# Splitting a block of 64x64 matmuls in a gated linear attention and feed-forward layer, and loading its first feed-forward weights one by one

**Profiler page.** How to read it: one execution, slowest core, us unless ns; L and a number is a source line. 1 busy time by engine, 2 the same in 40 slices (tenths; PEclk the granted TensorE clock), 3 DMA queues, 4 the chain that set the end, 5 groups by cost and what they waited for, 6 DMA issues and landing times.

```text
span 827.5 us, 16910 instructions; the slowest of 8 cores (820.1 to 827.5 us)
## 1 busy us (share of the span) xinstructions
PE 806.7 (97%) x5838; PEld 383.3 (46%) x5838; DVE 546.3 (66%) x786; ACT 294.6 (36%) x525; POOL 165.9 (20%) x148
## 2 busy tenths in 40 slices
PE   7799999999999999989999999999999999999998
PEld 3364445445554454434444444444444444444443
DVE  4434764764587547647545888888998899544565
ACT  1671358337733662236452233334333330000000
POOL 4100031122222220503211132322222122111110
PEclk9899999999999999989999999999999999999999
DMA  9999631576667639798626046677333016344543
GB/s 173 198 194 163 148 99 27 131 135 133 125 146 140 108 72 213 166 182 157 147 86 115 13 81 123 122 147 154 77 65 70 21 41 243 125 137 161 178 155 108
DMA packets 105267, 105.02 MB, mean 127 GB/s; under 512 B 66912, under 2 KB 79456, under 8 KB 104672
## 3 DMA queue, kind: packets, MB, share of 16 engines
q1 hardware_dynamic: 94432, 72.24, 36.2%
q0 software_dynamic: 10752, 31.70, 22.4%
HBM read 91.69 MB, written 25.69 MB: 142 GB/s over the span
## 4 chain that ended last, share of the span: by engine, by line
PE 94%; DMA 4%; issue 1%; DVE 0%; POOL 0%; ACT 0%; DVEq 0%; SPq 0%; ACTq 0%; POOLq 0%
PE p L809 26%; PE p L853 18%; PE p L659 14%; PE p L766 9%; PE p L571 8%; PE p L646 8%; PE p L746 7%; DMA s_wg<-wgT 3%; DMA s_yT<-s_y 1%; PE p L691 1%; PE p L728 1%; PE p L635 1%; PE p L708 1%; PE p L674 0%; PE p L731 0%
## 5 line engine op out<-in xcount | busy, mean ns | idle before, releaser
L809 PE MATMUL p<-s_x2T,s_wl 128*128 128x512 bf16 x576 | 130.4, 379 | 0.2 <-DVE s_hff L1030 0.2
L809 PE MATMUL p<-s_xm,s_wl 128*128 128x512 bf16 x432 | 99.1, 379 | 0.0
L809 PEld LDWEIGHTS p<-s_x2T,s_wl 128*128 128x128 bf16 x576 | 56.3, 98 | 68.3 <-issue 0.6
L766 PE MATMUL p<-s_x2T,s_wgu 128*128 128x512 bf16 x384 | 84.1, 379 | 0.2 <-issue 0.2
L1549 POOL TENSOR_TENSOR s_xr<-s_xr,s_bw 128x1024 f32<-128x1024 f32 x16 | 34.0, 2125 | 229.1 <-DMA s_xr<-xs 228.9
L571 PE MATMUL p<-s_wg,s_xT 128*128 128x512 bf16 x288 | 72.0, 397 | 5.6 <-DMA s_wg<-wgT 5.5
L1574 POOL TENSOR_TENSOR s_tc<-s_t,s_tc 128x1024 f32<-128x1024 f32 x18 | 43.0, 2392 | 169.5 <-ACT s_tc L1312 169.5
L646 PE MATMUL p<-s_wv,s_xT 128*128 128x512 bf16 x288 | 66.2, 379 | 0.0
L809 PEld LDWEIGHTS p<-s_xm,s_wl 128*128 128x128 bf16 x432 | 42.3, 98 | 51.0
L659 PE MATMUL p<-s_xT,s_wk 128*128 128x512 bf16 (+1 forms) x320 | 64.6, 358 | 0.0
L746 PE MATMUL p<-s_wo,s_yT 128*128 128x512 bf16 x256 | 60.6, 392 | 3.6 <-DMA s_yT<-s_y 3.6
(11 more groups left out here) (122 smaller groups left out, 1212.9 us busy)
## 6 DMA issues: line engine op xcount, KB each, us to landing
s_wl<-wli POOLq DMA_DIRECT2D x18, 512.0 KB, 7.3
s_xr<-xs SPq DMA_DIRECT2D x16, 512.0 KB, 4.7
x2d<-s_xr SPq DMA_DIRECT2D x16, 512.0 KB, 4.8
s_r<-x2d SPq DMA_DIRECT2D x32, 256.0 KB, 3.0
out<-s_r SPq DMA_DIRECT2D x32, 256.0 KB, 3.1
s_x<-xs SPq DMA_DIRECT2D x14, 512.0 KB, 5.3
s_b<-wdi POOLq DMA_DIRECT2D x8, 768.0 KB, 10.6
s_hl<-hsp SPq DMA_DIRECT2D x4, 1536.0 KB, 9.1
```

What stands on the lines that cost most here:

```text
L766: mm = t.matmul(p_ring[b][:], s_wgu[wgu_of(hc)[0]][:, at_w + TILE * j:at_w + TILE * (j + 1)], s_x2T[t4][:, 512 * j:512 * (j + 1)], start=( ...
L809: mm = t.matmul(p_ring[b][:], s_wl[u % 2][:, at_w + TILE * i:at_w + TILE * (i + 1)], rhs[:, 512 * i:512 * (i + 1)], start=(i == 0 and m no ...
```

**Old kernel.**

| What | Value |
|---|---|
| Time, median of 3 runs | 829.51 us |
| Time of the profiled execution | 829.03 us |
| Span of the profiled execution, slowest core (core 1) | 827.5 us |
| Spans of cores 0 to 7 | 820.8, 827.5, 821.3, 823.6, 820.8, 827.3, 822.9, 820.1 us |
| TensorE (PE) busy | 806.7 us, 97% of the span |
| VectorE, ScalarE, GpSimd busy | 66%, 36%, 20% |
| HBM traffic | 142 GB/s over the span |

**Task.**

```python
x = x + attn(layernorm(x), Wq, Wk, Wv, Wg, Wo, gamma, beta)   # x: (1, 16384, 1024)
x = x + ffn(layernorm(x), w_gate, w_up, w_down)               # hidden 3072

# attn: 16 heads of 64
q, k, v = x @ Wq.T, x @ Wk.T, x @ Wv.T
a = sigmoid(x @ Wg.T)
def step(h, inp):
    h = a_t[..., None] * h + k_t[..., None] * v_t[..., None, :]
    y_t = einsum('bhd,bhde->bhe', q_t, h)
y = layernorm(y) * gamma + beta
return y @ Wo.T

# ffn: weights are integers times 1/127
h = silu(x @ wg.T) * (x @ wu.T)
return h @ wd.T
```

**Change tried.** Before, window w had one block of 64x64 matmuls: B of w, then QK and ST of w+1. Now B of w stands at the start of the window, and QK and ST of w+1 stand half a period later, with projections between. A new step "ready" ahead of each part takes all waits of that part, those on its PSUM banks and the one on the bank of the step behind it. The six first weight blocks (wgu) were issued two at a time at the start of windows 11, 12 and 13; they are now issued one behind the window's y step and one behind its C step, each after a wait on that window's key transfer. The x2t rows are issued later (two in 11, two in 12, four in 13), and the hidden blocks are taken in another order, so that the weights 4 and 5 come later.

```diff
-    early = [(hc, t4) for t4 in range(3) for hc in range(F_EARLY)]
+    early = [(hc, t4) for t4 in range(2) for hc in range(4)] + [(hc, t4) for hc in (4, 5) for t4 in range(2)]
+    early += [(hc, 2) for hc in range(F_EARLY)]
...
-    weights = {11: (0, 1), 12: (2, 3), 13: (4, 5)}
-    rows = {11: (0, 1, 2, 3), 12: (4, 5), 13: (6, 7), 14: (8, 9)}
+    weights = {11: 0, 12: 2, 13: 4}
+    rows = {11: (0, 1), 12: (2, 3), 13: (4, 5, 6, 7), 14: (8, 9)}
...
-        if w >= 2:
-            out.append(("B", w))
-        if w + 1 < NW:
-            out += [("QK", w + 1), ("ST", w + 1)]
-        out += [("wgu", hc) for hc in weights.get(w, ())]
+        if w == 1:
+            out += [("ready", "A", 2), ("QK", 2), ("ST", 2)]
...
+        out += [("ready", "B", w), ("B", w)]
         if 4 <= w + 2 < NW:
             out.append(("kt", w + 2))
         out += [("x2t", r) for r in rows.get(w, ())]
...
         out += take(queue, 2)
         out.append(("ry", w))
         if w >= 3:
             out.append(("n2", w - 1))
+        if w in weights:
+            out.append(("wgu", weights[w], w))
         if 4 <= w + 1 < NW:
             out.append(("xr", w + 1))
         out += take(queue, 2)
+        if w + 1 < NW:
+            out += [("ready", "A", w + 1), ("QK", w + 1), ("ST", w + 1)]
...
         out += [("C", w), ("ln2", w)]
+        if w in weights:
+            out.append(("wgu", weights[w] + 1, w))
...
+            if kind == "ready":
+
+                w = st[2]
+                if st[1] == "B":
+                    t.wait_ge(g_vs, 2 * (w - 1))
+                    t.wait_ge(v_mask, 2 * (w - 1))
+                    t.wait_ge(v_h, 2 * w + 1)
+                    for hp in range(2):
+                        hold(("B", w, hp))
+                else:
+                    t.wait_ge(v_k, 8 * (group_of(w) + 1))
+                    t.wait_ge(v_q, 8 * group_of(w))
+                    for par in range(2):
+                        hold(("QK", w, par))
+                    state_inputs(w)
+                    for par in range(2):
+                        hold(("ST", w, par))
+                after = next(s for s in steps[at:] if s[0] in RING and s[0] not in ("B", "QK", "ST"))
+                hold((*after, 0))
...
             elif kind == "wgu":
-                hc = st[1]
+                hc, w = st[1:]
                 slot = wgu_of(hc)[0]
+                g_.wait_ge(kt_in[w % 2], 16 * ((w + 2) // 2 - NKT // 2 + 1))
```

More of the change, by code:

```diff
@@ L138, in order @@
                          (("F", hc, t4, "g"), ("F", hc, t4, "u"), ("es", hc, t4))[:3 if t4 < 2 else 2]]
-        if w >= 2:
-            out.append(("B", w))
-        if w + 1 < NW:
-            out += [("QK", w + 1), ("ST", w + 1)]
-        out += [("wgu", hc) for hc in weights.get(w, ())]
+        if w == 1:
+            out += [("ready", "A", 2), ("QK", 2), ("ST", 2)]
+            for _ in range(4):
+                out += [("wm", means.pop(0)), ("wm", means.pop(0))] + take(queue, 2)
+            continue
+        out += [("ready", "B", w), ("B", w)]
         if 4 <= w + 2 < NW:
@@ L146, in order @@
         out += [("x2t", r) for r in rows.get(w, ())]
[L147 to L150, removed]
         out += take(queue, 2)
@@ L559, in tensor_program, with hold, state_inputs @@
         busy = [None] * 8
+        held = set()
         def ring(key):
             b = bank[key]
-            if busy[b] is not None:
+            if busy[b] is not None and key not in held:
                 t.wait_ge(*busy[b])
             return b
+        def hold(key):
+            ring(key)
+            held.add(key)
+        def state_inputs(w):
+            if w < NKT:
+                t.wait_ge(v_km, 2 * (w + 1))
+            else:
+                t.wait_ge(kt_in[w % 2], 16 * (w // 2 - NKT // 2 + 1))
+            t.wait_ge(a_v, 2 * (w + 1))
         def gates(w, hf, b, j0, j1):
@@ L574, in gates @@
             return mm
-        for st in steps:
+        for at, st in enumerate(steps):
             kind = st[0]
-            if kind == "warm":
+            if kind == "ready":
[6 more added lines that the diff above has]
+                        hold(("B", w, hp))
+                else:
+                    t.wait_ge(v_k, 8 * (group_of(w) + 1))
[7 more added lines that the diff above has]
+                hold((*after, 0))
+            elif kind == "warm":
                 t.wait_ge(v_m, 1)
@@ L681, in tensor_program @@
                 g, wl, r = group_of(w), place(w), w - 2
-                t.wait_ge(v_k, 8 * (g + 1))
-                t.wait_ge(v_q, 8 * g)
                 for par in range(2):
@@ L697, in tensor_program @@
                 w = st[1]
[L698 to L702, removed]
+                if w < 2:
+                    state_inputs(w)
                 b = [ring((*st, par)) for par in range(2)]
@@ L717, in tensor_program @@
                 g, wl, r = group_of(w), place(w), w - 2
-                t.wait_ge(g_vs, 2 * (r + 1))
-                t.wait_ge(v_mask, 2 * (r + 1))
-                t.wait_ge(v_h, 2 * w + 1)
                 b = [ring((*st, hp)) for hp in range(2)]
```

**Outcome.** The kernel now needs 4.1% more time.

The changed kernel takes 862.42 us (median of 4 runs, 860.17 to 867.75) against 830.21 us for the kernel before in the same measurement. The ratio is 1.0413, with a 95% interval of 1.0378 to 1.0449. Now and then a run falls in a slower state in which some cores get a lower clock, as one of the kernel before did with 961.65 us: the medians here are of all runs, the ratios and intervals of the others alone. The median of the changed kernel lies 38.9 us above the forecast, 31.4 us above the upper end of its range.

The account below looks back on a forecast made before the run. TensorE was taken as the bound, with two disturbed cores setting the time: 829.5 us less 6 (about 4 from the loads, 2 from the block) gives 823.5 us, 8 in 10 between 817 and 831.

Parts of the forecast that it names:

- TensorE is the bound: Where the change acts, TensorE is busy for 97% of the span, so the block of 64x64 matmuls counts in full.
- The split is worth 2 us: Attention windows: 0.11 us saved on matmuls, up to 0.12 of issue; about 0.1 us in each of 16 windows, 2 in all.
- the second entry into the large matmuls: First projection behind a 64x64 block takes 1.83 us where others take 1.73; splitting pays a second 0.10 us.
- Loading the weights one by one: Weight loads behind each window's y transfer remove most of core 1's 6.5 us at the output projection; about 4 off the slowest.
- cores 1 and 5: Two disturbed cores, at 827.5 and 827.3 us, said to set the time; core 0 spans 820.8.
- The way named to the other side: Two more s_x2T row loads ahead of window 13's y transfer: two 6.5 us stalls, 842 us; slower by over 2%: 0.04.

**Why the prediction was wrong.**

The forecast was 823.5 us, and the kernel took 862.42. The main cause of the measured outcome is an order on GpSimd. One list of steps drives all engines. Step QK is not only TensorE's scores: on GpSimd it starts the copy of V into s_VS, which B needs. The change moved QK half a period back for TensorE's sake, and with it the copy went from ahead of step xr to behind it. Step xr adds a bias to a loaded row of x, and that load waits for the second norm of an earlier window. So B, which uses no residual, waited for a residual: 29.6 to 40.0 us on each core. With the copy put first again in the changed kernel, and nothing else touched, the time fell from 862.42 to 830.42 us and no core waited for the copy. With the two GpSimd jobs exchanged in the kernel before, its time rose by 5.6%, to 875.25 us.

The Trainium skill, "PSUM — Partial Sum Buffer", section "Engine vs sequencer instructions", says that GpSimd's queue, like ScalarE's and VectorE's, is a strict first-in, first-out queue. The traces agree: in the changed kernel GpSimd sat idle for 20.85 us ahead of an addition, with the copy behind it. The last piece of V had been written at 301.6 us, so the copy's input was there. GpSimd's timeline:

```profile
384.28 2.11 POOL L1577 TENSOR_TENSOR s_xr<-s_xr,s_bw 128x1024 f32<-128x1024 f32 x1 [20.85 <-DMA s_xr<-xs]
386.53 2.20 POOL L1546 COPY s_VS<-s_V 64x1024 bf16<-64x1024 bf16 x2
```

In the kernel before, GpSimd waited for the same load nearly as long, 20.14 us on the slowest core, but there the copy that the next B needs had been made ahead of it, and no core waited for it:

```profile
347.16 2.20 POOL L1518 COPY s_VS<-s_V 64x1024 bf16<-64x1024 bf16 x2
...
370.57 2.12 POOL L1549 TENSOR_TENSOR s_xr<-s_xr,s_bw 128x1024 f32<-128x1024 f32 x1 [20.14 <-DMA s_xr<-xs]
```

Point by point:

- TensorE is the bound, and the attention windows are an unbroken run of its pieces. Right for the kernel before, and the source of the error. A chain that shows TensorE alone says that the other engines are in time, not by how much. The forecast priced the move of QK and ST by their matmuls, and didn't ask what else these steps start on the other four engines: it put that at nothing, without a reason. This is the step that failed. What it left out, B's wait for the copy, came to 29.6 to 40.0 us on each core; the forecast had it nowhere, not as a rival either.
- The split is worth 2 us, forecast from the block's matmuls. Right in size, in part by luck. With the split, the copy first and the loads of before, the ratio was 0.9979 (0.9966 to 0.9993), 1.7 us. The block became shorter by 0.36 us (1.93 to 1.57) where 0.23 was forecast, and the second entry into the large matmuls cost the forecast 0.1 us. That is twice the forecast gain in each window, 16 times 0.26 = 4.2 us, and less than half of it reached the end. Each core then waited for s_yT (the turned y that the output projection reads) for 0.8 to 7.3 us; that these waits took the rest is likely, but not shown.
- Loading the weights one by one takes about 4 us off the slowest core. Wrong in sign. With the new loads alone in the kernel before (weights one by one, rows later, hidden blocks in the new order) the ratio was 1.0071 (1.0043 to 1.0098): they cost 6 us (0.0071 of 828.03). The longest wait for s_yT shrank from 3.6 to 1.5 us, but waits for the row loads of s_x2T of up to 6.5 us came in, and of ST of up to 10.9 us. What the weight loads would do without the moved rows was not measured. The forecast also took cores 1 and 5 for one case, disturbed by the weight loads. No row showed that, and core 5 of the kernel before had no wait for s_yT at all, but one of ST:

```profile
PE p L708 <- issue: 5.5, 1, 5.5
```

- The way named to the other side: two more row loads ahead of window 13's y transfer give two more stalls of 6.5 us each, 842 us. Wrong in place and in size. Ahead of that transfer the change takes two row loads away (six to four), and window 13's own four stand behind it on the queue (on the slowest core the y transfer at 355.14, the rows from 359.29). With the copy first, the changed kernel waited for s_yT for at most 1.6 us on a core and for the rows in s_x2T for 1.9 to 7.0, and took 830.42 us.
- The clock. On the slowest core the granted clock was 0.77 in the 40 us that held the longest wait, and 0.72 in the 11 us behind it: a share of the time at the lower of the two levels, 1.2 GHz instead of 2.4. The Trainium skill, "TensorE: Matmul & The Clock Gate", "Part 1: The HAM clock gate (the "warmup" mystery)", tells of these two levels and of idle time that brings the lower one; this trace agrees. The price is in the rows: the 32 matmuls behind the wait took 9.41 us, the same number before it 7.08.

```profile
353.75 7.08 PE L794 MATMUL p<-s_x2T,s_wgu 128*128 128x512 bf16 x32
...
390.41 9.41 PE L794 MATMUL p<-s_x2T,s_wgu 128*128 128x512 bf16 x32
```

The waits come first in the account. Core 0 went from 820.8 to 855.8 us: 31.6 of these 35.0 us are waits for the copy, and 3.4 us, net, are left for the clock and all the rest.

**What to carry to other kernels.**

Where one list of steps drives several engines, moving a step moves everything that hangs on its name. Before such a move, write down for each engine which job passes which, and for each passed job what it waits for; a job with a long wait must not come in front of one that the bound engine needs soon. And a wait on one or two cores in a crowded stretch is no free gain: first see which transfer stands in front of it on the queue.

**What the hardware showed that was not expected.**

The issue of a turned transfer on SyncE's queue isn't of fixed length. On the slowest core of the kernel before, the six transfers from s_a into s_x2T took 1217 to 1234 ns each to issue, and on core 5 one of them took 4.38 us. In window 13, behind four row loads, one took 10.81 us on the slowest core of the changed kernel and 12.52 us on core 3 with the new loads alone, and everything behind it on that queue, the s_xr load first, was held up for as long. Four rows are not needed for it: with the split, the copy first and the loads of before, two rows stand there, and one transfer from s_a took 7.87 us (core 4), and two row loads together 10.96 us (core 1). What makes an issue long is not shown.

With the waits of QK and ST both in front, the last 64x64 matmuls of QK and the first ones of ST alternate in the chain (an ST piece at 328.64, a QK piece at 328.67, with the split in place and the copy first). In the kernel before, with waits between them, all of QK came ahead of all of ST.
